# Relation weights in four pieces, unpacking in two parts, and the key-weight product between message tiles

## What was changed

The relation weights are loaded by four transfers of 128 x 512 in place of one of 128 x 2048, and each piece has its own split on ScalarE and VectorE. From relation 3 on, the pieces of the next relation are split one behind each of the first four drains of the present one, and the next load of a piece is issued behind the store of a block. TensorE waits for the pieces singly in the first block of a relation. The unpacking of the first direction is made in two parts, behind two drains. The tiles of the first direction that lie between relation blocks are spread to end four blocks sooner. The key-weight product is cut into five parts, which stand before the tiles 86, 89, 92, 95 and 98 (the second direction begins with tile 83); what VectorE and ScalarE do with it comes later, from tile 114. In the diff, calls that only got the argument `range(KB)` are left out.

```diff
...
     x_in = [sem(f"x_in{b}") for b in range(NB)]
-    wr_in = [sem(f"wr_in{k}") for k in range(2)]
+    wr_in = [[sem(f"wr_in{k}_{kb}") for kb in range(KB)] for k in range(2)]
     wq_in = [sem(f"wq_in{k}") for k in range(2)]
...
     PARKED = MD - 2 * MR
-    TILES_AT = [FIRST_AT + t * (LAST_AT - FIRST_AT) // PARKED if t < PARKED else LAST_AT for t in range(MD)]
+    TILES_AT = [FIRST_AT + t * (LAST_AT - 4 - FIRST_AT) // PARKED if t < PARKED else LAST_AT for t in range(MD)]
+    KEYS_AT = [MD + 3 * (c + 1) for c in range(KB + 1)]
+    A1_AT = KEYS_AT[-1] + 2 * MR
...
-        def load_wr(r, k):
-            sp.dma_start(wr_raw[:, k, :, :].rearrange("p b d -> p (b d)"),
-                         w_rel_t[bass.ds(r, 1), :, :].rearrange("a p n -> p (a n)")).then_inc(wr_in[k], 16)
+        def load_wr(r, k, kb):
+            sp.dma_start(wr_raw[:, k, kb, :], w_rel_t[r, :, kb * D:(kb + 1) * D]).then_inc(wr_in[k][kb], 16)
...
-        load_wr(0, 0)
+        for kb in range(KB):
+            load_wr(0, 0, kb)
         for n, a in enumerate((src, dst, etype)):
...
         load_brel(0, 0)
-        load_wr(1, 1)
+        for kb in range(KB):
+            load_wr(1, 1, kb)
         load_brel(1, 1)
...
-        def next_wr(i):
+        def next_wr(i, kb):
             if i + 2 <= R2:
-                sp.wait_ge(S["wr_hi"], i + 1)
-                sp.wait_ge(S["wr_lo"], i + 1)
-                load_wr(i + 2, i % 2)
-        next_wr(0)
+                sp.wait_ge(S["wr_hi"], KB * i + kb + 1)
+                sp.wait_ge(S["wr_lo"], KB * i + kb + 1)
+                load_wr(i + 2, i % 2, kb)
+        for kb in range(KB):
+            next_wr(0, kb)
         for j in range(R2):
             for b in range(NB):
-                if b == 3:
-                    next_wr(j + 1)
                 sp.wait_ge(S["hout_ready"], NB * j + b + 1)
...
                     .then_inc(h_saved[j % 2][b], 16)
+                if b < KB:
+                    next_wr(j + 1, b)
             if j + 2 < R2:
...
-        def split_wr(i):
+        def split_wr(i, pieces):
             if i > R2:
...
             k = i % 2
-            act.wait_ge(wr_in[k], 16 * (i // 2 + 1))
-            if i >= 2:
-                act.wait_ge(S["table_mm"], NB * (i - 1))
-            hi(wr_h[:, k, :, :], wr_raw[:, k, :, :], "wr_hi")
-        split_wr(0)
+            for kb in pieces:
+                act.wait_ge(wr_in[k][kb], 16 * (i // 2 + 1))
+                if i >= 2:
+                    act.wait_ge(S["table_mm"], NB * (i - 1))
+                hi(wr_h[:, k, kb, :], wr_raw[:, k, kb, :], "wr_hi")
+        split_wr(0, range(KB))
         for b in range(NB):
...
             hi(xn_h[:, :, b * RB:(b + 1) * RB], ps[:, b, 0:KB * RB].rearrange("p (k n) -> p k n", k=KB), "xn_hi")
-        split_wr(1)
+        split_wr(1, range(KB))
...
-        for i in range(1, R2 + 1):
-            split_wr(i + 1)
+        split_wr(2, range(KB))
+        for n in range(2 * NB, NB * R2):
+            if n % NB < KB:
+                split_wr(n // NB + 1, (n % NB,))
             for t in range(MD):
-                if TILES_AT[t] // NB == i:
+                if TILES_AT[t] == n:
                     split_msg(t)
         for t in range(MD, 2 * MD):
-            if t == MD + MR:
+            if t == A1_AT + 2:
                 hi_a1()
...
-        def split_wr(i):
+        def split_wr(i, pieces):
             if i > R2:
...
             k = i % 2
-            dve.wait_ge(S["wr_hi"], i + 1)
-            lo(wr_l[:, k, :, :], wr_raw[:, k, :, :], wr_h[:, k, :, :], "wr_lo")
-        split_wr(0)
+            for kb in pieces:
+                dve.wait_ge(S["wr_hi"], KB * i + kb + 1)
+                lo(wr_l[:, k, kb, :], wr_raw[:, k, kb, :], wr_h[:, k, kb, :], "wr_lo")
+        split_wr(0, range(KB))
         for b in range(NB):
...
-        def unpack(d):
+        def unpack_rows(d):
...
                                           op0=ALU.mult, op1=ALU.add))
+        def unpack_blocks(d):
             link(dve.tensor_scalar(tb[1][:, :], tile_no[0:1, :], base[0:1, d, 1:2], None, ALU.is_ge))
...
         for i in range(2, R2):
-            split_wr(i + 1)
             if i == R:
-                unpack(1)
-            for n in range(NB * i, NB * (i + 1)):
+                unpack_rows(1)
+                unpack_blocks(1)
+            for b in range(NB):
+                n = NB * i + b
                 for q in range(SQ):
...
                 drain(n)
+                if b < KB:
+                    split_wr(i + 1, (b,))
                 if n == SORT_AT[SN - 1] + 1:
-                    unpack(0)
+                    unpack_rows(0)
+                if n == SORT_AT[SN - 1] + 2:
+                    unpack_blocks(0)
...
         for t in range(MD - MR, 2 * MD):
-            if t == MD + MR:
+            if t == A1_AT:
                 scale_a1()
-            if t == MD + MR + 2:
+            if t == A1_AT + 4:
                 lo_a1()
...
             for kb in range(KB):
+                if b == 0:
+                    pe.wait_ge(S["wr_hi"], KB * i + kb + 1)
+                    pe.wait_ge(S["wr_lo"], KB * i + kb + 1)
                 mm = three(dst, xn_h[:, kb, cut], xn_l[:, kb, cut], wr_h[:, i % 2, kb, :], wr_l[:, i % 2, kb, :],
...
-        def keys_weights():
-            pe.wait_ge(S["lm_in"], 16 * 5)
-            pe.wait_ge(S["cols_in"], 16)
-            pe.wait_ge(S["hout_ready"], NB * R2)
-            for kb in range(KB):
+        def keys_weights(kb):
+            if kb == 0:
+                pe.wait_ge(S["lm_in"], 16 * 5)
+                pe.wait_ge(S["cols_in"], 16)
+                pe.wait_ge(S["hout_ready"], NB * R2)
+            if kb < KB:
                 for g in range(G):
...
                               start=(g == 0), stop=(g == G - 1))
+                return
             for g in range(G):
...
         for i in range(R2 + 1):
-            pe.wait_ge(S["wr_hi"], i + 1)
-            pe.wait_ge(S["wr_lo"], i + 1)
             if i == R2:
...
-        keys_weights()
-        segments(range(MD, 2 * MD))
+        for t in range(MD, 2 * MD):
+            if t in KEYS_AT:
+                keys_weights(KEYS_AT.index(t))
+            segments((t,))
...
```

More of the change, by code:

```diff
@@ L899, in _ @@
                                       op0=ALU.mult, op1=ALU.add))
-        split_wr(2)
+        split_wr(2, range(KB))
         for n in range(NB + 1, 2 * NB):
```

## The program it belongs to

```python
def _L0_gnn_ref(input, heads, tails, rel, W_self, b_self, W_rel, b_rel):
    # N = 625 nodes, D = 512, R = 8 relations, 10,000 edges, all float32
    h_self = input @ W_self.T + b_self
    H_all = jnp.einsum('rod,nd->rno', W_rel, input) + b_rel[:, None, :]   # 2 * R = 16 products
    msg_to_heads = H_all[rel, tails]
    msg_to_tails = H_all[rel + R, heads]
    agg = segment_sum(msg_to_heads, heads, N) + segment_sum(msg_to_tails, tails, N)
    return jax.nn.relu(h_self + agg)

x = x + _L0_gnn_ref(_layernorm(x), src, dst, edge_type_8, ...)
x = x + _L0_ffn_ref(_layernorm(x), ...)    # keys: k = xn @ Wk + bk; k @ aw1_w + aw1_b, and much more
```

## The kernel as it stood

| quantity | value |
|---|---|
| median of three runs | 2125.76 us (2125.46 to 2140.97) |
| profiled execution: its time, its span | 2130.34 us, 2128.6 us |
| busy TensorE, VectorE, GpSimd, ScalarE | 2026.0, 1302.7, 980.4, 714.1 us |
| TensorE's share of the chain that ended last | 82% |
| granted TensorE clock, mean of the profiled execution | 0.966 |

### One profiled run, no edit

How to read it: one execution, slowest core, us unless ns; L and a number is a source line. 1 busy time by engine, 2 the same in 40 slices (tenths; PEclk the granted TensorE clock), 3 DMA queues, 4 the chain that set the end, 5 groups by cost and what they waited for, 6 DMA issues and landing times.

```text
span 2128.6 us, 34067 instructions
## 1 busy us (share of the span) xinstructions
PE 2026.0 (95%) x12526; PEld 1891.9 (89%) x12526; DVE 1302.7 (61%) x2386; ACT 714.1 (34%) x1011; POOL 980.4 (46%) x893
## 2 busy tenths in 40 slices
PE   6999998878899999999999999999999999999997
PEld 5877766337799999999999999999999999999995
DVE  5896664664566555565666555556566555556565
ACT  2113333432333333333333333333333333333342
POOL 2564555760444444445444444444444444444444
PEclk9999999658899999999999999999999999999999
DMA  4456765673111112111221112111221112111121
GB/s 146 153 186 238 254 226 163 178 236 112 59 68 68 64 63 83 63 63 63 88 77 67 63 63 83 63 63 63 80 85 67 63 63 77 68 63 63 53 82 42
DMA packets 51063, 208.65 MB, mean 98 GB/s; under 512 B 6172, under 2 KB 10300, under 8 KB 35778
## 3 DMA queue, kind: packets, MB, share of 16 engines
q1 hardware_dynamic: 37730, 164.42, 21.2%
q0 software_dynamic: 13280, 43.53, 6.8%
HBM read 184.83 MB, written 23.09 MB: 98 GB/s over the span
## 4 chain that ended last, share of the span: by engine, by line
PE 82%; DVE 5%; POOL 4%; DMA 4%; issue 2%; ACT 2%; SPq 0%; DVEq 0%; POOLq 0%; ACTq 0%
PE ps L1196 23%; PE ps L1198 23%; PE ps L1197 23%; PE ps L1400 5%; PE ps L1450 3%; DMA msg<-h_table,row_i 3%; POOL tile_val L492 2%; POOL msg L509 2%; PE ps L1269 1%; ACT wr_h L595 1%; DVE msg_l L783 1%; PE ps L1270 1%; DVE wr_l L783 1%; DMA wr_raw<-in_w_rel_t 1%; DVE ht_l L783 0%
## 5 line engine op out<-in xcount | busy, mean ns | idle before, releaser
L1196 PE MATMUL ps<-z_h,w_h 128*128 128x314 f32 x2048 | 641.2, 313 | 3.8 <-DVE acc L1049 3.8
L1198 PE MATMUL ps<-z_h,w_l 128*128 128x314 f32 x2048 | 630.0, 308 | 0.0
L1197 PE MATMUL ps<-z_l,w_h 128*128 128x314 f32 x2048 | 627.6, 306 | 0.0
L517 POOL TENSOR_TENSOR w_l<-w_raw,w_h 128x512 fp32r<-128x512 f32 x256 | 335.6, 1339 | 223.0 <-ACT w_h L595 218.9
L1196 PEld LDWEIGHTS ps<-z_h,w_h 128*128 128x128 f32 x2048 | 386.4, 189 | 5.9 <-DVE acc L1049 4.0
L1197 PEld LDWEIGHTS ps<-z_l,w_h 128*128 128x128 f32 x2048 | 387.3, 189 | 0.2
L1198 PEld LDWEIGHTS ps<-z_h,w_l 128*128 128x128 f32 x2048 | 385.8, 188 | 0.0
L548 POOL TENSOR_TENSOR prob<-prob,srec 125x400 f32<-125x400 f32 x160 | 136.7, 855 | 503.1 <-DVE srec L1072 503.1
L1049 DVE TENSOR_TENSOR acc<-acc,ps 128x314 f32<-128x314 f32 x512 | 239.2, 477 | 111.9 <-PE ps L1198 111.8
L684 ACT ACTIVATE prob<-prob 125x400 f32<-125x400 f32 x160 | 86.0, 538 | 526.6 <-DVE prob L1068 526.6
L574 POOL TENSOR_TENSOR zacc<-zacc,zsq 128x628 f32<-128x628 f32 x128 | 197.6, 1544 | 140.2 <-ACT zsq L709 140.2
(11 more groups left out here) (223 smaller groups left out, 3458.8 us busy)
## 6 DMA issues: line engine op xcount, KB each, us to landing
w_raw<-in_wz_w SPq DMA_DIRECT2D x64, 1024.0 KB, 4.8
wq_raw<-in_wq_t SPq DMA_DIRECT2D x32, 1024.0 KB, 6.7
h_table<-hout SPq DMA_DIRECT2D x80, 250.0 KB
wr_raw<-in_w_rel_t SPq DMA_DIRECT2D x17, 1024.0 KB, 10.2
brow<-bqk_rows SPq DMA_DIRECT2D x32, 195.3 KB
wkv<-in_w_kv SPq DMA_DIRECT2D x4, 1024.0 KB, 7.8
brel<-in_b_rel SPq DMA_DIRECT2D x16, 250.0 KB
msg<-h_table,row_i POOLq DMA_INDIRECT x166, 4.6
```

Source lines behind the costliest of these rows:

```text
L517: pool.tensor_tensor(w1_l[f][:, h, :], w1_raw[:, h, :], w1_h[f][:, h, :].bitcast(F32), ALU.subtract).then_inc(S["w1_lo"], 1)
L1196: pe.matmul(dst, lh, rh, start=start, stop=False)
L1197: pe.matmul(dst, lh, rl, start=False, stop=False)
L1198: return pe.matmul(dst, ll, rh, start=False, stop=stop)
```

## Expected

TensorE, not always fed, was taken to pace the relations, and GpSimd's gathers the second direction. Gains of 10 + 8 + 1 us, less about 1 us for instructions, made 18 us: 2107.5 us predicted, range 2098 to 2120 us.

## On the chip

The kernel now needs 0.7% less time.

The changed kernel takes 2114.69 us (median of 8 runs, 2112.71 to 2125.62) beside 2128.47 us for the kernel before (8 runs, 2125.46 to 2140.97). The ratio is 0.993, with a 95% interval from 0.9916 to 0.9944: about 0.7% faster. The profiled execution spans 2112.3 us, where it was 2128.6 us.

The account below looks back on a forecast made before the run.

Parts of the forecast that it names:

- The key-weight product, forecast at 8 us: Before the second direction: undivided, it blocks TensorE 8.45 us and costs seven gathers, about 10 us; cut between tiles wins 8 us.
- half clock: Slower way: the product's parts run at half clock between tiles, costing 16.9 us instead of 8.45 us; with stalled relations, 2134 us.
- The relations, forecast at 10 us: 178 to 330 us: VectorE's whole split stalls TensorE 1.70 us in each of seven relations, 11.9 us; pieces win 10 us.
- That the gain of the relations counts in full: The 10 us won in the relations was added whole to the 18 us by which the kernel gets faster.
- Denser tiles as a way to a slower kernel: Relations: denser message tiles outrun the gathers, so stalls stay; with half-clock parts, 2134 us; slower by over 1% had chance 0.04.
- The early relations, taken as full: Early relations: TensorE is nearly full already, so with the halved unpacking at most 1 us is won.
- the unpacking, forecast at up to 1 us: First direction's unpacking, halved: worth at most 1 us.
- The sum: Whole kernel: 10 + 8 + 1 us won, less about 1 us for more instructions, gives 18 us.

## Looking back

### Why the prediction was right in its direction and range, and which terms were off

**The main cause.** The kernel got 0.7% faster because the row of 83 gathers of the second direction, which GpSimd issues and whose end the kernel's time follows (in eight traces the rest behind its last gather is 1664.8 to 1667.5 us), lost its gap. Before, GpSimd stood for 11.80 us: the ring of tile buffers between it and TensorE was full, while TensorE made the end of the self product (that of the nodes with their own weights) and the undivided key-weight product behind it. After, no gather behind the first waits over 0.31 us. The last gather starts 15.7 us sooner, of 16.3 us between the profiled spans: 11.5 us from the gap and 5.6 us from gathers that each took less time, less 1.4 us from a later start of the row. With the key-weight product moved alone the kernel took 0.9958 of the time before, and 3.89 us of the gap stayed; with everything but that, 0.9971, and 5.93 us stayed; together 0.993.

**The key-weight product, forecast at 8 us.** The prediction said that the undivided product lets the ring fill and costs gathers, and that its parts would find room between the tiles. This was right in mechanism and close in size: moved alone, it took 7.9 us off the gap, and the kernel won about 9 us. The parts did not run at half clock, which the prediction had named as a way to a slower kernel: a part of 16 took 1.93 us, four of them 7.7 us beside 7.12 us undivided. One reading was short: the gap began at 359.89 us, while TensorE was still in the self product, so the product was not its only cause.

**The relations, forecast at 10 us.** This is the term that was mis-sized. All other parts of the change together brought about 6 us, and in the traces the self product ended only about 4 us sooner (at 356.7 us, where the key-weight product had begun at 360.3 us). The prediction saw that the long split on VectorE delayed the next message tile, and took the tile's delay to go away with it. It did not ask what the first drain of a relation waits for next. That drain (VectorE takes a block of nodes out of PSUM and adds the bias) needs the relation's bias row. Before, it stood behind the split and two tiles, and its bias had been issued 25.5 us earlier (203.24 us for the drain at 228.71 us). In the changed kernel the drain is ready about 16 us after the issue, and the bias takes 19.4 us to land. So VectorE waits 20.3 us in five drains, and TensorE's stall at the start of that relation is 1.48 us instead of 1.70 us (all its waits for VectorE's one-hot tiles `hot` from 178 to 345 us: 10.8 us, before 16.7 us). With the bias rows loaded four relations ahead into four buffers, and nothing else changed, TensorE's idle time from 199 to 304 us fell from 6.8 us to 1.0 us (8.9 us before the change), and the ratio was 0.9905: about what the prediction had summed.

**That the gain of the relations counts in full.** The prediction added it to the end. With four bias buffers the self product ended 10.3 us sooner than in the changed kernel, but the first gather of the second direction only 4.6 us sooner, since it waited 12.18 us for the last stores of the table. In the changed kernel that wait is 5.94 us already, and the row of gathers starts 1.4 us later than before, when GpSimd was still busy with the first direction until 338.65 us. What the relations win reaches the end only as far as it closes the gap in the gathers or lets their row start sooner.

**Denser tiles as a way to a slower kernel.** The prediction feared that the denser tiles outrun the gathers. They did not eat the gain: with the tiles spread as before the ratio was 0.9941, not lower than 0.993, and the intervals overlap. Loading each relation's weights by one transfer instead of four left the waits on the bias at 19.4 us, so the four transfers are not their cause.

**The early relations, taken as full, and the unpacking, forecast at up to 1 us.** No such gain is seen. The first drain of all starts 1.3 us sooner (33.29 instead of 34.58 us), but the last drain ahead of the first message tiles starts 1.3 us later (179.93 instead of 178.67 us), and the drain behind these tiles 0.1 us sooner (185.42 instead of 185.52 us). So the lead of the start was used up between, and the prediction had no term for that loss. The unpacking in two parts was not tried alone.

**The sum.** 18 us was forecast; by the ratio 0.993 some 15 us came, about 9 from the key-weight product and 6 from the rest. The range held the time, and the faster time stayed within 1%. That the total came this near is in part luck: 5.6 of the 15.7 us at the last gather came from gathers that took less time, which no term of the prediction had, while the relations fell short.

### What to carry to other kernels

When a long operation is cut into pieces and moved, look at the operation that now comes first behind the same trigger, and at everything it waits for: a transfer that was hidden by 25.5 us of other work was not hidden by 16 us. Find the row of issues that sets the end of a stage (here 83 gathers on GpSimd), and price a change by the gap that it closes in that row and by when the row may start, not by the idle time it removes on another engine. Here a product of 8.5 us on TensorE, with the ring full, cost GpSimd 7.9 us of standing still, and divided among TensorE's own tiles it cost none of that.

### What the runs showed of the hardware that was not expected

A gather issued by GpSimd takes 0.95 us or about 1.3 us, and which of the two goes with when VectorE's `hot` operation (a comparison of 128 x 125, 0.28 us) starts. Counted over the 83 gathers of the second direction in the eight traces (the kernel before, the changed one and six variants): where a `hot` started 0.2 to 0.6 us after the gather did, 130 of 157 gathers took over 1.15 us; elsewhere 16 of 507 did. Before the change 24 of 83 fell into that window, after it 7, which goes with the 5.6 us by which the row of gathers got shorter beside the gap. The two are tied in the traces: before the change 18 of the 22 gathers over 1.15 us came in the 31 us right behind the gap, and all five traces with a gap have 16 to 52 such gathers, the three without one 4 to 8. In the longest execution seen in a trace (2133.37 us, the changed kernel with the tiles spread as before) 60 of 83 fell into the window, and the row took 127.4 us (105.9 us in the trace of the changed kernel). The coincidence is counted; that the one delays the other was not tried by taking the `hot` operations away.

The Trainium skill, page "SBUF — State Buffer", section "SBUF: two separate sides", says that for a DMA issued by GpSimd its cores write the descriptors, and that they are locked out of a shared port pair while VectorE runs an operation in a two-port mode. The traces agree as far as the added 0.35 us is near the 0.28 us of the `hot` operation; whether `hot` runs in such a mode, and the port, they do not show.

A transfer of 250 KB took 19.4 us from its issue to the end of VectorE's wait for it (207.00 to 226.42 us), with weights and table stores on the same queue and gathers beside it at a DMA share of 0.76 from 199 to 304 us. Issued 3.6 us sooner, in the kernel with each relation's weights in one transfer, it released VectorE at 226.08 us.
